# A graph-attention kernel with four of its ten attentions split by node halves, and a new order of calls on all engines

## The diff under test

A list `SPLIT` names the units that work by node halves: 0, 7, 8 and 9. For these the transposes, the upper and lower probabilities, the products, the ELU and the lower part of the ELU go by halves of the target nodes. A split unit has the same products in twice as many matmuls of half the columns; units 8 and 9 had that before, units 0 and 7 are new. Units 7 and 8 also get their maxima and inverses in two halves. The lists of calls of all engines are in another order; in PE's list there are 53 idle matmuls where there were 76: 18 before the first `make_hT` (32 before), 12 behind it (6 before), and 8 around the end of unit 8's products (16 before, all behind them).

```diff
+SPLIT = (0, 7, 8, 9)
...
             to = outputs(UNITS[n][1])
-            if UNITS[n][1] == OUT:
+            if n in SPLIT:
                 return in_half(yb, k), by_feature(ps[OT[k]]), in_half(to[0], k), in_half(to[1], k)
...
+        def probs(n, part, i):
+
+            bank = psum(tr_step(n), i)
+            if n in SPLIT:
+                half, c = divmod(i, 2)
+                return pT[part][:, cols(c, 2), cols(half, N // 2)], bank[:, :].rearrange("p (j i) -> p j i", j=2)
+            return pT[part][:, i, :], bank[:, :]
...
+            def half_transposes(n, half):
+
+                p = pp[P_SLOT[n]]
+                to = [bank(tr_step(n), 2 * half + c, probs_lo, NT * n + 2 * half + c + 1) for c in range(2)]
+                for tt in range(2):
+                    t = 2 * half + tt
+                    pe.wait_ge(unit_normalised, NT * n + t + 1)
                     for jt in range(NT):
-                        last = tp(to[jt][:, cols(t)], p[:, t, cols(jt)], ident[:, :])
-                        if t == NT - 1:
+                        last = tp(to[jt // 2][:, cols(2 * (jt % 2) + tt)], p[:, t, cols(jt)], ident[:, :])
+                        if tt == 1 and jt % 2 == 1:
                             last.then_inc(unit_transposed, 1)
...
+            def half_attention(n, half):
...
+                    if jt % 2 == 0:
+                        if half == 0:
+                            pe.wait_ge(*((outval_lo, 2 * b + jt // 2 + 1) if u == OUT else
+                                         (values_lo_made, 2 * head_count(b, u) + jt // 2 + 1)))
+                        pe.wait_ge(probs_lo, NT * n + 2 * half + jt // 2 + 1)
                     for ot in range(KC):
-                        last = split3(ps[OT[half]][:, cols(ot, N // 2)], cut(WM, ALL, jt, cols(ot)),
+                        last = split3(ps[OT[half]][:, cols(ot, N // 2)], cut(WM if u == OUT else values(b, u), ALL, jt, cols(ot)),
                                       cut(pT, ALL, jt, cols(half, N // 2)), jt == 0 and ot == 0, jt == NT - 1)
...
-            idle_first(8)
-            idle_first(4)
-            idle_first(8)
-            idle_nodes(1, 8)
-            spread_first_vectors()
-            idle_scales(4)
-            make_hT(0)
-            idle_nodes(0, 6)
+            idle_first(10)
+            idle_scales(8)
+            spread_first_vectors()
+            make_hT(0)
+            idle_scales(4)
+            idle_first(8)
             first_row()
...
-            output_attention(8, 0)
+            half_attention(8, 0)
             spread(9)
-            output_attention(8, 1)
             idle_output(4)
-            idle_output(4)
-            idle_output(4)
+            half_attention(8, 1)
             idle_output(4)
             ffn_up(0, 0)
+            half_transposes(9, 0)
             ffn_up(0, 1)
-            last_transposes()
             ffn_down(0, 0)
-            output_attention(9, 0)
+            half_transposes(9, 1)
+            half_attention(9, 0)
             ffn_down(0, 1)
-            output_attention(9, 1)
+            half_attention(9, 1)
```

On the other engines, around the end of unit 8 (ACT, then DVE, then POOL):

```diff
             elu_exp(8, 0)
             leaky(9, (0, 1))
-            leaky(9, (2,))
-            out_values(1, 0)
-            elu_exp(8, 1)
             elu_hi(8, 0)
             exps(9, (0,))
+            elu_exp(8, 1)
             exps(9, (1,))
+            out_values(1, 0)
+            out_values(1, 1)
             elu_hi(8, 1)
...
             masked(9, 0)
-            masked(9, 1)
             elu(8, 0)
             maximum(9, 0)
+            masked(9, 1)
             maximum(9, 1)
+            inverse(9, 0)
+            elu(8, 1)
+            normalise_rows(9, (0, 1))
             out_values_lo(1, 0)
-            elu(8, 1)
-            inverse(9, 0)
...
             elu_less(8, 0)
+            elu_lo(8, 0)
             elu_less(8, 1)
-            elu_lo(8, 0)
+            add_output_bias(0, 0)
             elu_lo(8, 1)
-            add_output_bias(0, 0)
```

More of the change, by code:

```diff
@@ L302, in halves @@
         def halves(n, half=1):
-            return half + 1 if n == 0 else n + 2 + (half if n == LAST else 0)
+            return n + sum(m < n for m in SPLIT) + (half + 1 if n in SPLIT else 1)
+        def probs(n, part, i):
[4 more added lines that the diff above has]
+            return pT[part][:, i, :], bank[:, :]
         def results(b, t):
@@ L605, in attention @@
                     for ot in range(KC):
-                        if jt == 0 and n:
+                        if jt == 0:
                             pe.wait_ge(elu_made, KC * (n - 1) + ot + 1)
@@ L645, in out_project @@
                         for k in range(KC):
-                            if half == 0 and tt == 0:
+                            if unit(h, b) in SPLIT:
+                                if tt == 0 and k == 0:
+                                    pe.wait_ge(elu_lo_made, KC * unit(h, b) + half + 1)
+                            elif half == 0 and tt == 0:
                                 pe.wait_ge(elu_lo_made, KC * unit(h, b) + k + 1)
@@ L724, in _ @@
             project_first(1)
+            weigh(1)
             idle_first(4)
-            idle_scales(4)
             project(0, 1, 0)
-            weigh(1)
+            weigh(2)
             project(0, 1, 1)
-            weigh(2)
+            idle_attention(4)
             weigh(3)
-            idle_attention(4)
+            half_transposes(0, 0)
             feature_rows(0)
-            transposes(0, 0)
             project(0, 2, 0)
             spread(1)
-            transposes(0, 1)
+            half_transposes(0, 1)
             project(0, 2, 1)
             feature_columns(0)
-            idle_between(3)
+            half_attention(0, 0)
+            spread(2)
             make_hT(1)
[L742 to L745, removed]
+            half_attention(0, 1)
             project(0, 3, 0)
             transposes(1, 0)
+            idle_between(3)
             spread(3)
@@ L925, in prob_hi @@
                 act.wait_ge(unit_transposed, NT * n + jt + 1)
-                if n:
+                if n and n not in SPLIT:
                     act.wait_ge(unit_attended, NT * (n - 1) + jt + 1)
-                copy(pT[0][:, jt, :], psum(tr_step(n), jt)[:, :]).then_inc(probs_hi, 1)
+                elif n and n - 1 in SPLIT and jt < 2:
+                    act.wait_ge(half_attended, SPLIT.index(n - 1) + 1)
+                elif n:
+                    act.wait_ge(unit_attended, NT * (n - 1) + 2 * (jt % 2) + 2)
+                copy(*probs(n, 0, jt)).then_inc(probs_hi, 1)
             def elu_exp(n, k):
@@ L938, in elu_exp @@
                     act.wait_ge(wa_set, 1)
-                if k == 0 and UNITS[n][1] == OUT:
-                    act.wait_ge(half_attended, UNITS[n][0] + 1)
+                if k == 0 and n in SPLIT:
+                    act.wait_ge(half_attended, SPLIT.index(n) + 1)
                 else:
@@ L1046, in _ @@
             values_hi(0, 0, 0)
+            values_hi(0, 0, 1)
+            first_column(1)
             leaky(0, (0, 1))
-            first_column(1)
-            values_hi(0, 0, 1)
+            leaky(0, (2, 3))
             exps(0, (0, 1))
-            leaky(0, (2, 3))
             exps(0, (2, 3))
@@ L1070, in _ @@
             exps(1, (2, 3))
-            leaky(2, (0, 1))
+            split_hT(1, 0)
+            split_hT(1, 1)
             elu_exp(0, 0)
             elu_exp(0, 1)
+            leaky(2, (0, 1))
             prob_hi(1, 0)
@@ L1082, in _ @@
             exps(2, (2, 3))
-            adjacency_float(0)
-            adjacency_float(1)
             values_hi(0, 3, 0)
-            values_hi(0, 3, 1)
             elu_exp(1, 0)
             elu_exp(1, 1)
+            values_hi(0, 3, 1)
+            leaky(3, (0, 1))
+            adjacency_float(0)
+            prob_hi(2, 0)
+            values_hi(1, 0, 0)
             copy_features(0)
-            prob_hi(2, 0)
             prob_hi(2, 1)
[L1092 to L1099, removed]
             leaky(3, (2, 3))
@@ L1102, in _ @@
             exps(3, (2, 3))
+            values_hi(1, 0, 1)
+            copy_features(1)
+            prob_hi(2, 2)
+            prob_hi(2, 3)
+            elu_hi(1, 0)
+            elu_hi(1, 1)
+            adjacency_float(1)
             leaky(4, (0, 1))
+            degrees(0)
             leaky(4, (2, 3))
-            elu_exp(2, 0)
-            values_hi(1, 1, 0)
-            elu_exp(2, 1)
             exps(4, (0, 1))
-            exps(4, (2, 3))
             prob_hi(3, 0)
             prob_hi(3, 1)
+            values_hi(1, 1, 0)
+            elu_exp(2, 0)
+            elu_exp(2, 1)
+            exps(4, (2, 3))
             values_hi(1, 1, 1)
+            prob_hi(3, 2)
+            leaky(5, (0, 1))
+            prob_hi(3, 3)
+            leaky(5, (2, 3))
             elu_hi(2, 0)
-            prob_hi(3, 2)
-            prob_hi(3, 3)
-            leaky(5, (0, 1))
             elu_hi(2, 1)
-            values_hi(1, 2, 0)
+            degrees(1)
```

(171 more changed lines are left out.)

143 lines of the change are left out of this document (58 added, 85 removed).

## What the kernel has to compute

```python
h = jnp.maximum(_layernorm(x), 0.0)
# layer 0: 4 attention heads, then one output attention over all 4 * 256 features
def _gat_heads(x, adj, W, a):
    Wh = jnp.einsum('bnf,hfo->bhno', x, W)
    f1 = jnp.einsum('bhno,ho->bhn', Wh, a[:, :O])
    f2 = jnp.einsum('bhno,ho->bhn', Wh, a[:, O:])
    e = f1[:, :, :, None] + f2[:, :, None, :]
    e = jnp.where(e > 0, e, LEAKY_ALPHA * e)
    e = jnp.where(adj[None, None] > 0, e, NEG_INF)
    attn = jax.nn.softmax(e, axis=-1)
    return jnp.einsum('bhnm,bhmo->bhno', attn, Wh)
h = elu(_gat_heads(h, adj, W_heads, a_heads)); h = concat_heads(h)
out = elu(_gat_heads(h, adj, W_out[None], a_out[None])[:, 0])
x = x + layernorm(relu(out @ w1 + b1) @ w2 + b2 + out) * gamma + beta
# layer 1: messages over the same adjacency
h = jnp.maximum(_layernorm(x), 0.0)
x = x + deg[None, :, None] * (h @ Wi.T + b) + jnp.einsum('ij,bjo->bio', adj, h @ Wj.T)
```

## Where the time went without the edit

| what | value |
|---|---|
| median of 3 runs | 194.66 us (194.24 to 194.81) |
| profiled execution: its time, its span | 193.96 us, 191.8 us |
| spans of the 8 cores | 190.4 to 191.8 us |
| granted TensorE clock, every core | 1.000 |
| PE busy | 183.5 us (96%), 1265 matmuls |
| DVE busy | 144.9 us (76%) |
| ACT busy | 134.7 us (70%) |
| POOL busy | 108.8 us (57%) |
| chain that ended last | PE 74%, POOL 10%, DVE 6%, issue 5%, ACT 4% |

### Profiler output for the unedited kernel

One profiled execution on the slowest core, in us unless ns is written; L12 is line 12 of the kernel. 1 busy time (PEld: TensorE's weight loads), 2 busy tenths in 40 slices (PEclk: granted clock), 3 DMA queues, 4 the chain that ended last, 5 costly groups with the idle time before them and its releaser, 6 DMA issues.

```text
span 191.8 us, 3740 instructions; the slowest of 8 cores (190.4 to 191.8 us)
## 1 busy us (share of the span) xinstructions
PE 183.5 (96%) x1265; PEld 168.0 (88%) x1265; DVE 144.9 (76%) x376; ACT 134.7 (70%) x284; POOL 108.8 (57%) x151
## 2 busy tenths in 40 slices
PE   3999999999999999999999999999969999999994
PEld 3989898878998998898989989899968997899794
DVE  2399999989778795933898865569765998898462
ACT  3529979979799978997899677872799157532310
POOL 4502299734239775458276867469689576725300
PEclk9999999999999999999999999999999999999999
DMA  4899000079600400000000400360000000000024
GB/s 125 256 298 355 14 0 3 2 194 94 183 0 0 109 5 0 2 0 3 0 0 0 111 1 0 111 186 36 2 0 3 0 0 3 0 0 0 0 73 151
DMA packets 5474, 11.13 MB, mean 58 GB/s; under 512 B 968, under 2 KB 2896, under 8 KB 5328
## 3 DMA queue, kind: packets, MB, share of 16 engines
q1 hardware_dynamic: 5456, 10.90, 20.9%
HBM read 9.85 MB, written 1.05 MB: 57 GB/s over the span
## 4 chain that ended last, share of the span: by engine, by line
PE 74%; POOL 10%; DVE 6%; issue 5%; ACT 4%; ACTq 0%; POOLq 0%
PE banks L426 20%; PE banks L428 19%; PE banks L427 19%; PE banks L581 7%; PE banks L454 4%; POOL Wo_lo L1806 3%; POOL Wp_lo L1788 2%; DVE pT_lo L1327 1%; POOL Wo_hi L1804 1%; ACT p L921 1%; DVE xb L1402 1%; POOL xb L1811 1%; DVE stats L1235 1%; POOL rstd L1736 1%; PE banks L590 1%
## 5 line engine op out<-in xcount | busy, mean ns | idle before, releaser
L1327 DVE TENSOR_TENSOR pT_lo<-banks,pT_hi 128x512 fp32r<-128x512 f32 x40 | 26.0, 684 | 12.2 <-ACT pT_hi L843 11.8
L1283 DVE CUSTOM_DVE_ANT_0 q<-mask,banks,some 128x512 f32<-128x512 bf16 x36 | 24.9, 741 | 6.8 <-PE banks L545 5.8
L921 ACT ACTIVATE p<-p,nm 128x512 f32<-128x512 f32 x40 | 28.5, 720 | 0.5 <-DVE rinv L1317 0.5
L843 ACT ACTIVATE pT_hi<-banks 128x512 fp32r<-128x512 f32 x40 | 21.7, 594 | 6.7 <-PE banks L581 6.6
L1715 POOL TENSOR_TENSOR h_lo<-yb,h_hi 128x512 fp32r<-128x512 f32 x14 | 18.0, 1294 | 13.9 <-ACT h_hi L843 13.9
L1710 POOL TENSOR_SCALAR yb<-yb 128x512 f32<-128x512 f32 x20 | 12.5, 637 | 20.4 <-ACT yb L946 20.4
L581 PE MATMUL banks<-ident,p 128*128 128x128 f32 x144 | 19.1, 274 | 0.3 <-DVE pT_lo L1327 0.3
L426 PE MATMUL banks<-Wo_hi,h_hi 128*128 128x256 f32 x64 | 18.6, 291 | 0.0
L428 PE MATMUL banks<-Wo_hi,h_lo 128*128 128x256 f32 x64 | 18.1, 283 | 0.0
L427 PE MATMUL banks<-Wo_lo,h_hi 128*128 128x256 f32 x64 | 18.0, 281 | 0.0
L581 PEld LDWEIGHTS banks<-ident,p 128*128 128x128 f32 x144 | 16.2, 140 | 1.6 <-DVE pT_lo L1327 0.7
(11 more groups left out here) (214 smaller groups left out, 610.1 us busy)
## 6 DMA issues: line engine op xcount, KB each, us to landing
p<-adj SPq DMA_DIRECT2D x2, 512.0 KB, 7.3
xb<-x SPq DMA_DIRECT2D x2, 512.0 KB, 9.6
p<-L_gnn_W_out SPq DMA_DIRECT2D x1, 1024.0 KB, 13.1
turned_heads<-W_heads_turned SPq DMA_DIRECT2D x1, 768.0 KB, 10.5
xa<-x SPq DMA_DIRECT2D x2, 256.0 KB, 2.8
y<-L_gnn_W_heads SPq DMA_DIRECT2D x2, 256.0 KB, 6.8
yb<-L_gnn_W_heads SPq DMA_DIRECT2D x2, 256.0 KB, 10.4
xa<-adj_turned SPq DMA_DIRECT2D x1, 512.0 KB, 5.3
```

What stands on the lines that cost most here:

```text
L843: return nc.scalar.activation(out_ap, in_ap, ACT.Copy)
L921: nc.scalar.activation(p[:, t, :], p[:, t, :], ACT.Exp, bias=nm[:, n % 2, t:t + 1], accum_out=rsum[:, t:t + 1]).then_inc(unit_exp, 1)
L1283: nc.vector.tensor_tensor_reduce(out=q[:, t, :], in0=mask[:, t, :], in1=psum("row", n)[:, :], scale=some[:, t:t + 1] if n else 1.0, scalar ...
L1327: tt(pT[1][:, jt, :], psum(tr_step(n), jt)[:, :], f32(pT[0][:, jt, :]), ALU.subtract).then_inc(probs_lo, 1)
```

## Timing with the edit

New time over old: 1.0095, so slower.

| what | before | after |
|---|---|---|
| median | 194.66 us (193.93 to 195.43, 5 runs) | 196.50 us (196.34 to 196.80, 5 runs) |
| ratio to before, 95% interval | 1 | 1.0095 (1.0061 to 1.0130) |
| spans of the 8 cores in the profile | 190.4 to 191.8 us | 189.9 to 194.4 us |
| PE, DVE, ACT, POOL busy | 183.5, 144.9, 134.7, 108.8 us | 183.9, 148.0, 134.8, 108.7 us |

The account below looks back on a forecast made before the run. The prediction took TensorE, busy for 96% of the span, to bound the kernel. Its terms, -0.7 - 0.3 + 0.4 - 2.4 + 0.8 = -2.2 us, gave 192.5 us, between 190.6 and 195.0.

Parts of the forecast that it names:

- the start gives 0.7 us: At the start, 18 idles ahead of the first transposes instead of 32, 12 behind instead of 6: 0.7 us gained.
- VectorE must pass the gain on: VectorE, nearly full from 10 to 40 us, has to pass on the gain at the start, counted as 0.7 us.
- Its rival: Reordered VectorE and GpSimd lists deliver a dense-middle operand late; TensorE stalls a microsecond, keeps its old end: 195.6 us; slower 0.17.
- splitting costs 0.4 us: In units 0 and 7, 48 products of 512 columns become 96 of 256 columns, adding about 0.4 us.
- three idles fewer give 0.3: In the first units, three idle matmuls fewer on TensorE save 0.3 us.
- unit 8's ELU gives 2.4: Behind unit 8, its lower ELU half moves ahead of unit 9's steps; of 3.4 us without work, 2.4 go.
- unit 9's rows ahead of the second FFN half give back 0.8 us: Near the end, unit 9's normalised rows, now ahead of the second FFN half, cost about 0.8 us.

## Looking back

### Why the prediction was wrong

The forecast was 192.5 us, faster with a chance of 0.70; measured were 196.50 us for 194.66 before, outside its range (190.6 to 195.0).

By stages, the slowest core after against the slowest before: to the first row +1.3 us for -0.7 forecast; from there to unit 1's transposes +2.4 for about -0.1; to the first FFN matmul -1.6 for about -2.2; behind it +0.6 for +0.8. The two early stages failed, the second of them by most.

**The main cause.** In the first 40 us the new order sets VectorE's normalising of unit 0's last two row tiles beside GpSimd's subtraction that makes the lower part of the third head's weights. On five of eight cores in the profile the second of these tiles took 1,514 ns (core 3) instead of some 485 ns, VectorE fell about a microsecond behind, and TensorE then stood 1.6 to 1.7 us for it. The stage from the first row to unit 1's transposes took 29.65 to 29.95 us on these five cores, 27.7 to 27.8 on the three others and 27.6 on the slowest core before. The kernel's time is that of its slowest core, so five of eight are enough. With one wait added on GpSimd, so that its subtraction starts behind the normalising, no tile was stretched on any core and the kernel took 195.14 us instead of 196.50 (ratio to before 0.9981, 0.9938 to 1.0023, against 1.0095, 1.0061 to 1.0130; the intervals lie apart).

The Trainium skill, page "SBUF — State Buffer", section "Who interferes with whom", says that VectorE in a two-port mode, which a tensor-by-scalar operation can enter, and GpSimd use one pair of ports, and that the one that issues second stands until the first has finished. The trace agrees: on core 3 GpSimd's subtraction ran from 24.29 to 25.55 us at its usual 1.3 us, and the tile issued just behind it, at 24.3, was done only at 25.8. It agrees the other way round too: with the old idle matmuls at the start, one core issued the tile first and the subtraction some 0.1 us later, and there the tile took its usual time and the subtraction 1.52 us. The wait is booked as duration of the instruction, not as idle time.

**Why only some cores.** On the three quick cores VectorE had waited 0.56 to 1.06 us for the load of the second graph's nodes. That held back GpSimd's node scales, which the new order puts ahead of the subtraction, and so the subtraction came when the normalising was over. The other five had the load in time and met the overlap. With the old idle matmuls at the start it was the same: the two cores with that load late (by 0.27 and 1.59 us) had no stretched tile, the six others had one. That the late load is what spares them is read from the order of the rows; it was not tried.

**Step: "the start gives 0.7 us".** The forecast took the idle matmuls ahead of the first transposes for a cost that can be cut, and the six more behind them at about 0.12 us each. The transposes did begin earlier, at 8.65 us on core 3 and 8.09 on core 6, where the slowest core before had 9.77. But on core 3 they took 1.56 us instead of 0.79, and the twelve idle matmuls behind them 2.54 us from start to start (2.70 in flight, 0.225 each, as the early ones had) where six had taken 0.91. So the first row began there at 12.75 us for 11.47 before; on core 6 it began at 10.46. The first row's start moved from core to core by 2.3 us where it had moved by 1.3. In four traces with 18 idle matmuls ahead of the transposes the latest core began its first row at 12.47 to 14.41 us (on the core with 14.41 a load was late as well), in four with 32 ahead at 11.34 to 11.47. The idle matmuls that the change cut had thus not been a cost alone: with them, the six behind the transposes took the same 0.91 or 0.92 us on all 32 cores.

The Trainium skill, page "TensorE: Matmul & The Clock Gate", Part 1, says that the number of slow matmuls at a start changes between executions of one kernel. The spread seen here lies between the cores of one execution: 10.39 to 12.47 us in the kernel before with the new start.

In time, the new start alone on the kernel before cost nothing that could be measured (194.60 us, ratio 0.9997, 0.9970 to 1.0025). In the changed kernel the old start gave 195.28 us for 196.50 (ratios 1.0033, 0.9992 to 1.0074, and 1.0095, 1.0061 to 1.0130), and with the subtraction held back as well 193.44 for 195.14 (0.9949, 0.9916 to 0.9981, and 0.9981, 0.9938 to 1.0023); both pairs of intervals overlap. So the gain forecast for the start did not come, and how much the new start costs beside the overlap stays open: nothing by the first of these, 0.3 to 0.6% by the ratios of the other two.

**Step: "VectorE must pass the gain on".** This is the step that cost most. The prediction named VectorE as nearly full from 10 to 40 us and still carried the gain through, with nothing in the sum for a wait there; measured were some 2.0 us more on the cores with the stretched tile than on the others (29.65 to 29.95 us for 27.7 to 27.8). Even the others passed nothing on: ten idle matmuls fewer stand in that stage, which at 0.12 us each would be 1.2 us, and it took 27.7 us where all eight cores before had 27.6. It looked at the order of VectorE's list only around unit 8, and at no place for what GpSimd would be doing at that time. Its rival, an operand that comes late, had the right kind and nearly the right time (195.6 us), but put it in the dense middle and at unit 9, with "a microsecond"; it was in the first 30 us and worth more, so that the nearness of its number is luck.

**Step: "splitting costs 0.4 us, three idles fewer give 0.3, unit 8's ELU gives 2.4".** The count of idles was wrong: ten fewer stand ahead of unit 1's transposes and three more behind them, seven fewer in all. About -2.2 us of these terms belong to the stretch from unit 1's transposes to the first FFN matmul (unit 8's ELU and the split of unit 7), which went from 102.25 to 100.64 us, minus 1.6. The sign was right, and so was the mechanism at unit 8. Its size was not: unit 8's lower half came 0.58 us after TensorE was free, and eight idles still stand in the way, so that 3.4 us became 1.8, and not 1.0. That gain of 1.6 us is as large as the gain of the whole stretch; the split of unit 7 and the three idles more do not show in it, and what made up for them was not traced.

**Step: "unit 9's rows ahead of the second FFN half give back 0.8 us" (of the gain: a cost).** The stretch behind the first FFN matmul grew by 0.5 to 0.6 us. Right in kind, a little large.

**The rest, measured.** With GpSimd's subtraction held back and the old idle matmuls at the start, the changed kernel took 193.44 us, ratio to before 0.9949 (0.9916 to 0.9981): the rest of the change is a gain, of 0.5%, where the forecast without its gain at the start was 1.5 us, 0.8%. A first theory blamed the place of the split of the head vectors, behind the stretched tile; put back ahead, it only moved the wait: TensorE stood 1.74 us for the feature row instead, and the time was 197.16 us (ratio 1.0116, 1.0044 to 1.0189).

**What the new order also brought.** TensorE's first product on the turned head weights now stands nearer to the start (15.54 us on core 6, 18.31 on core 6 before). In six traces of kernels with the new order TensorE waited for the load of these weights by 0.27 to 1.62 us on 18 of 48 cores; in the two traces with the old order, on none of 16. On three of the 18 the granted clock read 0.50 right behind, and the second stage took 29.9 to 32.8 us. One of these is the slowest core of the 193.44 us kernel (192.3 us, the others at most 191.0), which has no stretched tile. No run moved that product back, so what it costs in time is not known.

### What to carry to other kernels

When calls are set in another order, list for each VectorE step that reads and writes SBUF alone what GpSimd does at that time: a short step there can take longer than the other engine's instruction, and the profile books it as duration, so compare the longest of a group with its median. A result that TensorE waits for may only be the next one of a late engine; moving it ahead moves the wait, and only the delay of the engine itself is worth taking out. Where the slowest of eight cores counts, read the spans of all cores before the page: two groups in one execution pointed here to a race with a load, and the latest core to the start. Idle matmuls ahead of the first real ones are not to be counted as a cost before every core is read without them.

### What the runs showed of the hardware

- A wait can cost the clock as well. On core 3 of the changed kernel TensorE stood from about 24.5 to 26.2 us; the granted clock, 0.99 in the stretch before, then read 0.50, its lower level of 1.2 GHz. The view by windows of that core (PE, PEld, DVE, ACT, POOL busy, then granted clock, DMA share and GB/s):

```profile
23.40:26.20 2.80, 1.09 (x10) 0.85 (x10) 2.40 (x6) 2.74 (x7) 2.14 (x4) 0.99 0.00 0
26.20:28.70 2.50, 2.48 (x6) 0.99 (x7) 2.31 (x4) 0.00 (x0) 2.33 (x4) 0.50 0.00 0
28.70:31.00 2.30, 2.30 (x16) 2.23 (x15) 0.68 (x1) 0.84 (x2) 2.22 (x3) 0.81 0.00 0
```

  Cores 0, 1 and 7 had a stand of 1.6 to 1.7 us at the same place and kept 1.00 there. Their stage took 29.65 to 29.74 us, that of cores 2 and 3 with the lower clock 29.92 and 29.95: only 0.2 us more, since cores 0, 1 and 7 stood another 0.60 to 0.63 us for VectorE near 35 us and the two others did not. Behind a wait for a load it was the same: of 18 cores that waited 0.27 to 1.62 us near 16 us, three had 0.50 next, after waits of 0.97, 1.09 and 1.30 us, and the one that had waited 1.62 us kept 1.00.
- At the start the record of the clock and the spacing of the matmuls differ: on core 3 twelve idle matmuls took 2.70 us from 10.21 on (1.68 on core 6), in a stretch whose granted clock reads 1.00:

```profile
10.21:12.75 2.54, 2.54 (x15) 2.54 (x13) 2.20 (x7) 1.09 (x2) 0.00 (x0) 1.00 1.02 325
```

- Two engines at once can make one instruction of 0.49 us last 1.51 us with the same operands, while the longer one of the two (1.26 us beside 1.29 alone) shows nothing. Which of the two pays goes by the order of issue: issued some 0.1 us behind the tile, the longer one took 1.52 us and the tile 0.49.
